# Joining a tile's first row with its run inside the chain stage of a graph-attention kernel

### What does this kernel compute?

```python
def _tconv(x, src, dst, edge_attr, ...):       # H = 4 heads of C = 64
    q, k, v = x @ Wq + bq, x @ Wk + bk, x @ Wv + bv
    e = edge_attr @ We
    logits = einsum('ehc,ehc->eh', q[dst], k[src] + e) / sqrt(C)
    m = segment_max(logits, dst)
    ex = exp(logits - m[dst])
    denom = segment_sum(ex, dst)
    agg = segment_sum((v[src] + e) * (ex / (denom[dst] + 1e-16))[:, :, None], dst)
    return agg + x @ Ws + bs
h = relu(_tconv(layernorm(x), ...layer 1))
x = x + _tconv(h, ...layer 2)
x = x + experts(layernorm(x))                  # 8 experts, the best 2 for each node
```

### Which lines change?

The chain stage gathers each tile's last row and also its first row. Two scans (forwards, then backwards) give each run's maximum, each last row is scaled by its weight, and a third scan, in three groups of at most 128 columns on transposed rows, sums the runs instead of the weight matrices and their products. The first row is joined with the run that reaches it in this stage and stored, in two halves. So a node needs one row: the middle and the last blocks gather one row a node, and only divide by the sum of weights. `last_blocks` has six slots for gathered pairs in place of three. Setup drops the mask and the head rows and loads two small tables of destinations more. The diff, cut to its core:

```diff
             def part_rows(j, s):
-                if later(j):
-                    pool.wait_ge(s_vec, j * FRONT - (2 * FRONT - 2))
-                col = slice(j, j + 1) if isinstance(j, int) else ds(j, 1)
-                nc.gpsimd.tensor_copy(idx[:, s], k["rows"][:, col].rearrange("p o r -> p (o r)")
-                                      ).then_inc(s_idx, 1)
-                wait_alone(pool, s_idx, j + 1, s_ppassed)
-                for r in range(2):
-                    nc.gpsimd.indirect_dma_start(
-                        part[:, s, r], None, tables["part"],
-                        bass.IndirectOffsetOnAxis(idx[:, s, r:r + 1], 0)).then_inc(s_part[s], 16)
+                if j >= 2:
+                    pool.wait_ge(s_vec, (j - 1) * FRONT)
+                nc.gpsimd.indirect_dma_start(part[:, s], None, tables["part"],
+                                             bass.IndirectOffsetOnAxis(k["rows"][:, j:j + 1], 0)
+                                             ).then_inc(s_part[s], 16)
...
-                    v.wait_ge(s_part[s], use * 32)
-                    c.after(nc.vector.tensor_tensor(mx[:], part[:, s, 0, MAXAT:ROW], part[:, s, 1, MAXAT:ROW],
-                                                    ALU.max))
-                    nc.vector.tensor_tensor(dm[:], part[:, s, :, MAXAT:ROW],
-                                            mx[:, None, :].to_broadcast([P, 2, H]), ALU.subtract
-                                            ).then_inc(s_dm, 1)
+                    v.wait_ge(s_part[s], use * 16)
+                    c.after(nc.vector.tensor_scalar(den[:], part[:, s, C:MAXAT:HW], 1e-16, None, ALU.add))
+                    c.after(nc.vector.reciprocal(den[:], den[:]))
...
                 if gather:
-                    v.wait_ge(s_sc, j + 1)
                     c.after(nc.vector.tensor_tensor(
-                        scaled[:], part[:, s, :, 0:MAXAT].rearrange("p r (h c) -> p r h c", h=H),
-                        sc[:].unsqueeze(3).to_broadcast([P, 2, H, HW]), ALU.mult))
-                    c.after(nc.vector.tensor_tensor(scaled[:, 0], scaled[:, 0], scaled[:, 1], ALU.add))
-                    c.after(nc.vector.tensor_scalar(den[:], scaled[:, 0, :, C], 1e-16, None, ALU.add))
-                    c.after(nc.vector.reciprocal(den[:], den[:]))
-                    c.after(nc.vector.tensor_tensor(
-                        joined[:].rearrange("p (h c) -> p h c", h=H), scaled[:, 0, :, 0:C],
+                        joined[:].rearrange("p (h c) -> p h c", h=H),
+                        part[:, s, 0:MAXAT].rearrange("p (h c) -> p h c", h=H)[:, :, 0:C],
                         den[:].unsqueeze(2).to_broadcast([P, H, C]), ALU.mult))
                     nc.vector.tensor_tensor(z[:, s], joined[:], block_of(skip, j), ALU.add).then_inc(s_z, 1)
...
-            for c in range(CH):
-                nc.gpsimd.indirect_dma_start(last[:, c], None, tables["part"][0:NULL], bass.IndirectOffsetOnAxis(
-                    k["chain_rows"][:, c:c + 1].bitcast(U32), 0)).then_inc(s_in, 16)
+            for i, (buffer, landed) in enumerate(((last, s_in), (first, s_first))):
+                for c in range(CH):
+                    nc.gpsimd.indirect_dma_start(
+                        buffer[:, c], None, tables["part"][0:NULL],
+                        bass.IndirectOffsetOnAxis(k["chain_rows"][:, i, c:c + 1].bitcast(U32), 0)
+                        ).then_inc(landed, 16)
...
-            te.wait_ge(s_run, 1)
+            te.wait_ge(s_top, 2)
+            for i in range(2):
+                for c in range(CH):
+                    tr = nc.tensor.transpose(ps_top[i][:, c], top[:, c * CR + 1 - i:(c + 1) * CR + 1 - i],
+                                             k["ident"][0:H, 0:H])
+                tr.then_inc(s_r, 1)
             for c in range(CH):
-                tr = nc.tensor.transpose(ps_r[0:CR, c * H:(c + 1) * H], run[:, c * CR:(c + 1) * CR],
-                                         k["ident"][0:H, 0:H])
-            tr.then_inc(s_r, 1)
...
+                te.wait_ge(s_weighed, c + 1)
+                for g, lo, hi in GROUPS:
+                    tr = nc.tensor.transpose(ps_in[0:hi - lo, g, c * CR:(c + 1) * CR], last[:, c, lo:hi],
+                                             k["ident"][0:CR, 0:CR])
+                    if c == CH - 1:
+                        tr.then_inc(s_in_turn, 1)
+            for g, lo, hi in GROUPS:
+                te.wait_ge(s_sofar, g + 1)
                 for c in range(CH):
-                    for e in range(c + 1):
-                        mm = nc.tensor.matmul(ps_o[0:CR, c, h * HW:(h + 1) * HW],
-                                              wgt[:, h, e, c * CR:(c + 1) * CR],
-                                              last[:, e, h * HW:(h + 1) * HW], start=(e == 0), stop=(e == c))
-                    if h == H - 1:
-                        mm.then_inc(s_o, 1)
+                    tr = nc.tensor.transpose(ps_o[0:CR, c, lo:hi], sofar[0:hi - lo, g, c * CR:(c + 1) * CR],
+                                             k["ident"][0:hi - lo, 0:hi - lo])
+            tr.then_inc(s_o, 1)
...
-            c.after(nc.vector.tensor_tensor(k["chain_new"][:, 1:T], dlb[0:H, 1:T], dlb[0:H, 0:T - 1],
-                                            ALU.not_equal))
-            c.after(nc.vector.tensor_scalar(k["chain_new"][:, 1:T], k["chain_new"][:, 1:T], LOW, None, ALU.mult))
+            new = k["chain_new"]
+            nc.vector.memset(new[:, :, 0:1], 0.0)
+            nc.vector.memset(k["chain_same"][:, 0:1], 0.0)
+            c.after(nc.vector.tensor_tensor(k["chain_same"][:, 1:T], dlb[:, 1:T], dlb[:, 0:T - 1], ALU.is_equal))
...
-            c.after(nc.vector.tensor_scalar(t2[:], t2[:], float(NULL), None, ALU.add))
-            c.after(nc.vector.tensor_copy(k["rows"][:, :, 1], t2[:]))
+            c.after(nc.vector.scalar_tensor_tensor(out=cnt[:], in0=tf[:], scalar=float(NULL + 1), in1=t1[:],
+                                                   op0=ALU.add, op1=ALU.subtract))
+            c.after(nc.vector.tensor_tensor(cnt[:], cnt[:], t2[:], ALU.mult))
+            c.after(nc.vector.tensor_tensor(t1[:], t1[:], cnt[:], ALU.add))
+            c.after(nc.vector.tensor_copy(k["rows"][:], t1[:]))
...
             v.wait_ge(s_t, 1)
-            nc.vector.tensor_tensor_scan(run[:], k["chain_new"][:], ps_t[0:H, 0:T], LOW, ALU.add, ALU.max
+            nc.vector.tensor_tensor_scan(run[:, ::-1], k["chain_new"][:, 0], ps_t[0:H, 0:T], LOW, ALU.add, ALU.max
                                          ).then_inc(s_run, 1)
+            v.wait_ge(s_run, 1)
+            nc.vector.tensor_tensor_scan(top[:, T:0:-1], k["chain_new"][:, 1], run[:], LOW, ALU.add, ALU.max
+                                         ).then_inc(s_top, 1)
             v.wait_ge(s_r, 1)
...
+            nc.vector.tensor_tensor(arg[:], last[:, :, MAXAT:ROW], ps_top[0], ALU.subtract).then_inc(s_arg, 1)
+            v.wait_ge(s_r, 2)
+            v.wait_ge(s_first, 16 * CH)
+            top_of_first = first[:, :, MAXAT:ROW]
+            c.after(nc.vector.tensor_tensor(met[:], ps_top[1],
+                                            k["chain_starts"][:].unsqueeze(2).to_broadcast([CR, CH, H]), ALU.add))
+            c.after(nc.vector.tensor_tensor(out[:, :, MAXAT:ROW], met[:], top_of_first, ALU.max))
+            nc.vector.tensor_tensor(sides[:, 0], top_of_first, out[:, :, MAXAT:ROW], ALU.subtract).then_inc(s_side, 1)
+            nc.vector.tensor_tensor(sides[:, 1], met[:], out[:, :, MAXAT:ROW], ALU.subtract).then_inc(s_side, 1)
+            def by_head(ap):
+                return ap.rearrange("p c (h x) -> p c h x", h=H)
+            def of_head(ap, n):
+                return ap.unsqueeze(3).to_broadcast([CR, n, H, HW])
+            v.wait_ge(s_weight, 1)
+            for q in range(CH):
+                rows = by_head(last[:, q:q + 1, 0:MAXAT])
+                nc.vector.tensor_tensor(rows, rows, of_head(weight[:, q:q + 1], 1), ALU.mult).then_inc(s_weighed, 1)
+            v.wait_ge(s_share, 1)
+            c.after(nc.vector.tensor_tensor(by_head(begun[:]), by_head(first[:, :, 0:MAXAT]),
+                                            of_head(shares[:, 0], CH), ALU.mult))
+            for g, lo, hi in GROUPS:
+                v.wait_ge(s_in_turn, g + 1)
+                nc.vector.tensor_tensor_scan(sofar[0:hi - lo, g, 1:T + 1], k["chain_same"][0:hi - lo],
+                                             ps_in[0:hi - lo, g, 0:T], 0.0, ALU.mult, ALU.add).then_inc(s_sofar, 1)
+            v.wait_ge(s_o, 1)
+            for q in range(0, CH, 2):
+                rows = by_head(out[:, q:q + 2, 0:MAXAT])
+                c.after(nc.vector.tensor_tensor(rows, by_head(ps_o[0:CR, q:q + 2, 0:MAXAT]),
+                                                of_head(shares[:, 1, q:q + 2], 2), ALU.mult))
+                nc.vector.tensor_tensor(rows, rows, by_head(begun[:, q:q + 2]), ALU.add).then_inc(s_out, 1)
         @block.scalar
         def _(act):
...
```

(188 more changed lines are left out.)

37 lines of the change are left out of this document (7 added, 30 removed).

### Where does the old version spend its time?

How to read it: one execution, slowest core, us unless ns; L and a number is a source line. 1 busy time by engine, 2 the same in 40 slices (tenths; PEclk the granted TensorE clock), 3 DMA queues, 4 the chain that set the end, 5 groups by cost and what they waited for, 6 DMA issues and landing times. The chain is left out here.

```text
span 2309.1 us, 52666 instructions
## 1 busy us (share of the span) xinstructions
PE 1974.4 (86%) x9157; PEld 1205.0 (52%) x9158; DVE 1647.8 (71%) x2878; ACT 1409.6 (61%) x5010; POOL 1234.7 (53%) x1271
## 2 busy tenths in 40 slices
PE   5889999999999995677999999999999842489886
PEld 2356555555655552333565555555565522456664
DVE  7678888887887885586888888888888728622221
ACT  1238887887888885122688888888788826211111
POOL 4256655655665562364666656666565427055554
PEclk9999999999999997699999999999999955599998
DMA  5668888888888884565888888888888666523332
GB/s 172 171 213 253 254 253 251 251 250 250 257 250 247 256 253 140 184 184 146 257 258 258 251 258 249 250 259 252 244 260 255 212 193 155 168 48 52 54 52 36
DMA packets 346240, 476.53 MB, mean 206 GB/s; under 512 B 66943, under 2 KB 279399, under 8 KB 346186
## 3 DMA queue, kind: packets, MB, share of 16 engines
q0 software_dynamic: 87648, 237.00, 38.1%
q1 hardware_dynamic: 257726, 238.12, 32.7%
q10 hardware_dynamic: 812, 0.83, 0.1%
HBM read 399.50 MB, written 94.38 MB: 214 GB/s over the span
## 5 line engine op out<-in xcount | busy, mean ns | idle before, releaser
L888 POOL DMA_INDIRECT e_work<-kv_table,e_si x880 | 899.9, 1023 | 597.3 <-PE e_ps_s L934 324.8
L907 PE MATMUL e_ps_e<-e_we,e_ft 112*128 112x256 f32 x3520 | 886.3, 395 | 63.3 <-DMA e_ft<-in_ft 37.0
L987 ACT ACTIVATE e_work<-e_work 128x64 f32<-128x64 f32 x3520 | 888.4, 335 | 11.3
L907 PEld LDWEIGHTS e_ps_e<-e_we,e_ft 112*128 112x128 f32 x3520 | 639.2, 191 | 285.6 <-issue 148.0
L1044 DVE TENSOR_TENSOR e_work<-e_work,e_ps_e 128x1024 f32<-128x1024 f32 x440 | 533.9, 1213 | 44.4 <-DMA e_work<-kv_table,e_si 42.9
L1055 DVE TENSOR_TENSOR e_prod<-e_work,e_ps_q 128x512 f32<-128x512 f32 x440 | 297.9, 677 | 95.1 <-issue 93.8
L919 PE MATMUL e_ps_q<-q,e_hotT 64*128 x880 | 306.7, 429 | 15.5 <-issue 13.4
L1005 ACT COPY e_q_odd<-q 64x256 f32 x440 | 176.8, 402 | 220.6 <-issue 190.2
L934 PE MATMUL e_ps_s<-e_work,e_seg 128*64 128x264 f32 x1760 | 300.3, 420 | 11.7 <-issue 11.7
L922 PE MATMUL e_ps_q<-e_q_odd,e_hotT 64*128 64x256 f32 x880 | 306.9, 429 | 0.0
L1062 DVE TENSOR_REDUCE e_lg<-e_prod 128x8 f32<-128x512 f32 x440 | 299.3, 680 | 3.0
(11 more groups left out here) (259 smaller groups left out, 1668.1 us busy)
## 6 DMA issues: line engine op xcount, KB each, us to landing
e_ft<-in_ft SPq DMA_DIRECT2D x880, 112.0 KB
partials<-e_res SPq DMA_DIRECT2D x440, 132.0 KB
e_drow<-local_dst SPq DMA_DIRECT2D x176, 80.0 KB
e_work<-kv_table,e_si POOLq DMA_INDIRECT x880
kv_table<-first_outs SPq DMA_DIRECT2D x25, 256.0 KB
kv_table<-middle_outs SPq DMA_DIRECT2D x25, 256.0 KB
w<-in_w1x SPq DMA_DIRECT2D x8, 512.0 KB, 10.3
w<-in_w2x SPq DMA_DIRECT2D x8, 512.0 KB, 9.6
```

Of the source, the lines that this page charges most:

```text
L888: nc.gpsimd.indirect_dma_start(work[:, par, i, p, KAT:SLOT], None, tables["kv"], bass.IndirectOffsetOnAxis(si[:, par, g:g + 1], 0), bounds ...
L907: mm = nc.tensor.matmul(ps_e[:, pair_slot(par, p), i], ft[:, par, i, p, c], we[:, c], start=(c == 0), stop=(c == 1))
L987: mul = nc.scalar.activation(row[:, h * HW:h * HW + C], row[:, VAT + h * C:VAT + (h + 1) * C], ACT.Copy, scale=row[:, h * HW + C:(h + 1) * ...
```

### What were the times without the change?

| what | us |
|---|---|
| median of three runs | 2314.4 |
| profiled execution, its own time | 2311.24 |
| its span in the trace | 2309.1 |
| TensorE busy | 1974.4 (86%) |
| VectorE busy | 1647.8 (71%) |
| ScalarE busy | 1409.6 (61%) |
| GpSimd busy | 1234.7 (53%) |

### What was predicted before the run?

The core waits for each touched stage: TensorE was to pace the middle blocks, with shorter last blocks and chain stages. 23 + 27 + 8 - 1 = 57 us off gave 2257 us, between 2240 and 2277.

### What happened to the run time?

The edit saved 3.4% of the run time.

The changed kernel takes 2237.36 us (median of 4 runs, 2235.8 to 2239.11), the kernel before in the same session 2314.68 us (4 runs, 2313.34 to 2317.23). The ratio is 0.9664, 95% interval 0.9648 to 0.9679: 77.3 us, or 3.4%, faster. The forecast of 2257 us (2240 to 2277) had the direction and fell short of the size by 20 us, just outside its range.

The account below looks back on a forecast made before the run.

Parts of the forecast that it names:

- Middle blocks: Steady middle blocks: VectorE's loop falls to about 2.5 us, TensorE sets the pace at about 4.1 us, 20 us off.
- The middle blocks' start, 3 us: Start of the middle blocks: halved gathers gain 3 us.
- Last blocks (the stage after layer 2), 3.3 us a pair of blocks and 24 us: Last blocks: with VectorE's joining work gone, a pair takes 3.3 us instead of 5.15; 13 pairs give 24 us.
- Last blocks, the start, 3 us: Start of the last blocks: a gain of 3 us.
- Chain stages, 4 us each: Two chain stages: 24.2 us of work becomes about 18, but late first rows and loads leave 4 us off each.
- The way to a slower kernel, by bound transfers: Last blocks' transfers bind, loads and gathers stretch, longer scans cost 5 us per chain stage: 2325 us; slower at 0.02.
- Setup, 1 us: Setup: waiting for two small transfers more adds 1 us.

### Why was the prediction too cautious?

The main cause of the 77 us is that a node now needs one gathered row and no joining. That took the middle stage from 144.5 to 113.7 us and the stage after layer 2 from 94.4 to 57.6 us. With the new chain stage alone, and two rows a node gathered and joined as before, the kernel took 2305.3 us against 2316.8 for the kernel before beside it: a gain of 11.6 us out of 77.3. That kernel had three slots for gathered pairs, as before; what the six are worth by themselves no run shows.

The forecast had this mechanism right and took 20 us too little for it. It counted 57 us: 23 in the middle stage, 27 in the stage after layer 2, 8 in the two chain stages, less 1 in setup. The stages of the trace gave 30.8, 36.8, 11.2 and -1.6. Two terms make most of the miss: TensorE's time for a middle block (4.1 us forecast, 3.66 measured) and the start of the stage after layer 2 (3 us forecast, 10.7 measured).

- **Middle blocks: that TensorE would set the pace was right, its time for a block was too long, and this missed by the most.** The forecast gave a block 4.1 us, by adding 3.60 for the products and 0.4 for the transposes, and a gain of 20 us over the steady blocks. Measured are 3.66 us in the undisturbed stretch. Those durations overlap: the transposes of a block start 0.16 us before the row of the earlier products ends, and start to start the two transposes and the first product are only 0.11 us apart. From the first z (the joined rows plus the skip, which TensorE transposes) to the last the stage shrank by 28.4 us (118.4 to 90.0), 8.4 more than forecast. The kernel before could have told it: its product rows of 3.60 us are eight passes that start 0.43 us apart, which makes 3.44. The Trainium skill, "TensorE: Matmul & The Clock Gate", section "Step-by-step: what each phase is for", says that the drain of one matmul overlaps the fill of the next; the rows agree by the 0.16 us of overlap (their ends are modelled, so the 3.66 us from start to start is the surer number).
- **The middle blocks' start, 3 us: right.** The first z comes 8.7 us after the stage's start instead of 11.7. A small new wait ate some of the steady gain: four times, while the next pass's features are loaded, VectorE waits for the transfer of q to free a buffer, 8.6 us in all; the mean block is 3.75 us, not 3.66.
- **Last blocks (the stage after layer 2), 3.3 us a pair of blocks and 24 us: right in kind, 3 short.** VectorE still sets the pace, as forecast. A pair takes 3.07 us on average and 27.0 us are gained from the first x to the last (63.8 to 36.8).
- **Last blocks, the start, 3 us: missed, 10.7 measured.** The forecast counted the halved gathers of the first pair. It overlooked that the old program joined the first pair after it had prepared the second, so that eight gathers stood ahead of the first join and now two do. Six gathers less at 1.25 us are 7.5 us; the rows of the last one land 1.1 us sooner, and the first join is 2.1 us shorter. The tail became 0.9 us longer.
- **Chain stages, 4 us each: 7.6 and 3.6.** The forecast took about 18 us for the scans, transposes and scalings from the last rows' arrival to the store, and then allowed for first rows that come late and loads that end last. The work itself took 11.7 us, and with the wait for the first rows it was 17.1. The rows were late because of the loads, by 5.4 and 5.6 us of waiting: with the loads put behind these rows the wait fell to 1.8 us. That the stage can't end before its loads cost nothing here: in the first stage they had landed before VectorE was done. It did cost with the loads behind the rows, where this stage grew from 28.3 to 30.3 us. The second stage gained less than the first because its last wait was for the store of the joined rows, beside weight loads: 6.5 us from VectorE's end to the next stage, against 2.9 in the first. Over the two stages the step was 3.2 us short.
- **The way to a slower kernel, by bound transfers: not seen.** In the last blocks they rose from 158 to 202 GB/s.
- **Setup, 1 us: 1.6.** The forecast had nothing for the edge passes, which are 2.5 and 3.0 us longer in the profile after. In the profiles of the four experiments they take 1544.2 to 1547.3 us together, as after (1546.9), and 1541.4 in the one profile of before. Whether that belongs to the change (other addresses of buffers, say) or to the spread of runs wasn't settled: there is one profile of the kernel before, of an execution (2311.24 us) faster than any of its timed runs. The stages without the edge passes add up to 77.2 us, what the medians differ by, which speaks for the spread of runs.

Why the gain was so large in the stage after layer 2 is that two loads of nearly equal length were cut at once. There VectorE had about 5.15 us a pair and GpSimd four gathers of 1.25 us, 5.0. A second gather put back alone held a pair at 4.92 us and cost 26.8 us over the kernel; the joining work put back alone held it at 5.24 us and cost 50.7 us. Half of the change brought that stage from 94.4 down to 81.7 or 87.3 us, the whole one to 57.6. In the middle blocks the two were not equal: the second gather put back alone took that stage from 113.7 to 117.5 us, the joining work to 138.9.

### What carries over to other kernels?

Before work is taken off the engine that sets a stage's pace, read the load of the next one: here GpSimd's gathers stood 3% under VectorE's work in the stage after layer 2, and with only one of the two cut a pair still took 4.92 or 5.24 us, against 5.32 before and 3.07 with both cut. Cost a stream by the distance of its starts, not by the sum of its rows' durations. And for the first item of a pipeline, read in the program's order what its engine must have seen before it, since a stage's start can hold as much as a few of its rounds.

### What did the runs show of the hardware?

Some of VectorE's operations took longer while GpSimd worked on SBUF. The 128x256 add that makes z takes 0.42 us in the first blocks, where GpSimd has nothing to add, and 0.72 us in the steady ones beside GpSimd's own 128x256 add. The timeline of the kernel after, first an early block, then a steady one:

```profile
951.57 0.42 DVE L636 TENSOR_TENSOR middle_z<-middle_joined,skip 128x256 f32<-128x256 f32 x1
...
978.05 0.83 POOL L599 TENSOR_TENSOR middle_outs<-middle_outs,middle_x_in 128x256 f32<-128x256 f32 x1 [1.65 <-DVE middle_outs L649]
978.45 0.72 DVE L636 TENSOR_TENSOR middle_z<-middle_joined,skip 128x256 f32<-128x256 f32 x1
```

It costs nothing now, since TensorE sets the pace there. In the kernel before, the 128x520 product took 0.70 us in the first blocks and 1.17 where GpSimd's add ran beside it, on the engine that did set the pace. Not every operation grew: the 128x256 product ahead of this z took 0.41 us, though GpSimd's add began while it ran.

A gather of 98 rows issued beside a large load landed late: 6.2 us from issue to landing (median of the eight gathers of first rows) against 2.7 with the load behind them, and 5.4 us of waiting on VectorE against 1.8. The Trainium skill, "DMA: Bandwidth & Descriptors", section "Queues, rings and completion order", says that each DMA engine takes turns between the queues that have work for it; that fits rows that are late by some us, but not by the 13 us that the 3200 KB load takes. No run here shows the turns themselves.
